# One embedding table of a recommender kept column-wise in SBUF and read by register offsets

### Which function is being tuned?

```python
h = jax.nn.relu(dense @ W0 + b0)
h = jax.nn.relu(h @ W1 + b1)
b_mlp_out = h @ W2 + b2
emb = jax.vmap(lambda tbl, idx: tbl[idx])(emb_tables, emb_indices)   # 26 tables of 6250 x 128
sparse = jnp.transpose(emb, (1, 0, 2))
T = jnp.concatenate([b_mlp_out[:, None, :], sparse], axis=1)
Z = jnp.einsum('bnd,bmd->bnm', T, T)
row, col = jnp.triu_indices(27, k=1)
combined = jnp.concatenate([b_mlp_out, Z[:, row, col]], axis=1)
return combined @ Wp + bp
```

### Which lines change?

Table 24 leaves the gathers. Before the loop it is loaded into SBUF, in space that vecT uses later, turned by TensorE in 50 pieces and evicted by ScalarE and VectorE into "columns" (feature by row). In the loop each of the two engines reads 16 indices at a time into registers, in the first four groups of a tile, and copies one column a sample into vecT. The indices of tables 22, 24 and 25 that are needed across partitions or in one are spread by TensorE from those already loaded; the broadcast load of table 25's indices goes. SyncE's rows come from table 22 instead of 23. Tables 0 to 19 keep their groups of four; 20 to 22 and 23 make the last two groups.

```diff
-    PICKED = TABLES - 1
-    BY_ROW = PICKED - 2
-    PIECES = [(0, 2), (2, 13), (13, PICKED)]
+    BY_COLUMN, BY_PRODUCT = TABLES - 2, TABLES - 1
+    GATHERED = TABLES - 2
+    BY_ROW = GATHERED - 2
+    LOCAL = TABLES - BY_ROW
+    PIECES = [(0, 2), (2, 13), (13, TABLES)]
+    COPY_STEPS = 4
+    ACT_ROWS = 16
+    DVE_ROWS = 16
+    assert COPY_STEPS * (ACT_ROWS + DVE_ROWS) == P
...
+    FIRST_LOADS = -(-AHEAD * SET // LOADED)
+    TURNS = -(-CUTS // GROUP)
...
+        columns = sb("columns", [P, VOCAB])
+        column_parts = columns[:, :].rearrange("d (p c) -> d c p", c=CUTS)
...
+        stage = vecT_all[:, :, :, :].rearrange("p s b n -> p (s b n)")[0:CUT, 0:CUTS * D]\
+            .rearrange("p (c d) -> p c d", d=D)
...
-            sp.dma_start(near_raw, indices[BY_ROW:BY_ROW + 1, :]).then_inc(near_loaded, 16)
-            for k in range(CUT_LOADS):
+
+            def load(dst, n, k, loaded):
                 cuts = slice(k * LOADED, (k + 1) * LOADED)
                 for a, b in ((0, EVEN), (EVEN, CUT)):
-                    sp.dma_start(hot_table[a:b, cuts, :],
-                                 tables[PICKED, :, :].rearrange("(p c) d -> p c d", c=CUTS)[a:b, cuts, :])\
-                        .then_inc(table_loaded[k], 16)
+                    sp.dma_start(dst[a:b, cuts, :],
+                                 tables[n, :, :].rearrange("(p c) d -> p c d", c=CUTS)[a:b, cuts, :])\
+                        .then_inc(loaded[k], 16)
+
+            for k in range(FIRST_LOADS):
+                load(hot_table, BY_PRODUCT, k, table_loaded)
+            for k in range(CUT_LOADS):
+                load(stage, BY_COLUMN, k, stage_loaded)
+            for k in range(FIRST_LOADS, CUT_LOADS):
+                load(hot_table, BY_PRODUCT, k, table_loaded)
...
+            def spread_hot(h, dst):
+                for t in range(4 * h, 4 * h + 4):
+                    mm = pe.matmul(dst[:, (t % 4) * P:(t % 4 + 1) * P],
+                                   local[:, BY_PRODUCT - BY_ROW, t:t + 1].to_broadcast([P, P]), ident[:, :],
+                                   start=True, stop=True)
+                mm.then_inc(idx_turned, 1)
+
+            def turn_idx(n, tiles, dst):
+                for k, t in enumerate(tiles):
+                    mm = pe.matmul(dst[0:1, k * P:(k + 1) * P], local[:, n - BY_ROW, t:t + 1], ident[:, :],
+                                   start=True, stop=True)
+                mm.then_inc(idx_turned, 1)
+
             pe.wait_ge(dense_loaded, 16)
-
-            for t in range(TILES):
-                if t % 4 == 0 and t >= 8:
-                    pe.wait_ge(denseT_copied, t // 4 - 1)
-                mm = pe.matmul(dense_ps[(t // 4) % 2][0:FEATURES, (t % 4) * P:(t % 4 + 1) * P],
-                               dense_sb[:, t, :], ident[:, :], start=True, stop=True)
-                if t % 4 == 3:
-                    mm.then_inc(denseT_done, 1)
+            turn_dense(0)
+            turn_dense(1)
+            pe.wait_ge(local_ready, 1)
+            spread_hot(0, idx_ps[0])
+            turn_idx(BY_ROW, range(1, TILES // 2, 2), idx_ps[1])
+            turn_idx(BY_ROW, range(TILES // 2 + 1, TILES, 2), idx_ps[2])
+            for h in (2, 3):
+                pe.wait_ge(denseT_copied, h - 1)
+                turn_dense(h)
+            for h in (1, 2, 3):
+                spread_hot(h, idx_ps[2 + h])
+            for h in range(4):
+                pe.wait_ge(idx_copied, h + 1)
+                turn_idx(BY_COLUMN, range(4 * h, 4 * h + 4), idx_ps[h])
...
             hot_rows(0, 0, AHEAD * SET)
+            pe.wait_ge(idx_copied, 10)
+            for c in range(CUTS):
+                g, place = c // GROUP, c % GROUP
+                if c % LOADED == 0:
+                    pe.wait_ge(stage_loaded[c // LOADED], 32)
+                if place == 0 and g >= 2:
+                    pe.wait_ge((columns_dve, columns_act)[g % 2], g // 2)
+                mm = pe.transpose(flat_ps[g % 2][:, place * CUT:(place + 1) * CUT], stage[:, c, :],
+                                  ident[0:CUT, 0:CUT])
+                if place == GROUP - 1 or c == CUTS - 1:
+                    mm.then_inc(stage_turned, 1)
             pe.wait_ge(mlp_loaded, MLP_LOADS * 16)
+            pe.wait_ge(columns_dve, (TURNS + 1) // 2)
+            pe.wait_ge(columns_act, TURNS // 2)
...
+                    if ACT_ROWS:
+                        pe.wait_ge(picked_act, SLOTS * i + s + 1)
+                    if DVE_ROWS:
+                        pe.wait_ge(picked_dve, SLOTS * i + s + 1)
...
-            act.dma_start(hot_raw[:, :], indices[PICKED:PICKED + 1, :].to_broadcast([P, BATCH])).then_inc(hot_loaded, 16)
...
+            def copy_hot(h, turn):
+                act.wait_ge(idx_turned, turn + 1)
+                act.activation(hot_row[:, 2 * h:2 * h + 2, :, :].rearrange("q i s p -> q (i s p)"), idx_ps[turn],
+                               ACT.Copy).then_inc(idx_copied, 1)
...
+            for h in range(4):
+                act.wait_ge(idx_turned, h + 7)
+                act.activation(column_idx[:, 2 * h:2 * h + 2, :, :].rearrange("a i s p -> a (i s p)"),
+                               idx_ps[h][0:1, :], ACT.Copy).then_inc(idx_copied, 1)
...
+            for g in range(1, TURNS, 2):
+                act.wait_ge(stage_turned, g + 1)
+                c, m = GROUP * g, min(GROUP, CUTS - GROUP * g)
+                act.activation(column_parts[:, c:c + m, :], flat_ps[1][:, 0:m * CUT].rearrange("d (c p) -> d c p", p=CUT),
+                               ACT.Copy).then_inc(columns_act, 1)
+            act.wait_ge(columns_act, TURNS // 2)
+            act.wait_ge(columns_dve, (TURNS + 1) // 2)
+            act.wait_ge(idx_copied, 10)
...
+                        if ACT_ROWS and k < COPY_STEPS:
+                            first = k * ACT_ROWS
+                            _, picks = nc.values_load_multi_w_load_instructions(
+                                column_idx[:, bass.ds(i, 1), s, first:first + ACT_ROWS].rearrange("a b p -> a (b p)"),
+                                engines=[mybir.EngineType.Activation], min_val=0, max_val=VOCAB - 1,
+                                skip_runtime_bounds_check_because="clamped to the table's rows by VectorE")
+                            for p, pick in enumerate(picks):
+                                made = act.activation(vecT[s][:, first + p, 1 + BY_COLUMN:2 + BY_COLUMN],
+                                                      columns[:, bass.ds(pick, 1)], ACT.Copy)
+                            if k == COPY_STEPS - 1:
+                                made.then_inc(picked_act, 1)
...
+            for g in range(0, TURNS, 2):
+                dve.wait_ge(stage_turned, g + 1)
+                c, m = GROUP * g, min(GROUP, CUTS - GROUP * g)
+                dve.tensor_copy(column_parts[:, c:c + m, :], flat_ps[0][:, 0:m * CUT].rearrange("d (c p) -> d c p", p=CUT))\
+                    .then_inc(columns_dve, 1)
+            dve.wait_ge(idx_copied, 10)
             dve.memset(gram_ps[:, :, :], 0.0).then_inc(gram_zeroed, 1)
+            dve.wait_ge(columns_dve, (TURNS + 1) // 2)
+            dve.wait_ge(columns_act, TURNS // 2)
+            dve.wait_ge(one_ready, 1)
+            dve.wait_ge(hot_zeroed, 1)
...
+                        if DVE_ROWS and k < COPY_STEPS:
+                            first = COPY_STEPS * ACT_ROWS + k * DVE_ROWS
+                            _, picks = nc.values_load_multi_w_load_instructions(
+                                column_idx[:, bass.ds(i, 1), s, first:first + DVE_ROWS].rearrange("a b p -> a (b p)"),
+                                engines=[mybir.EngineType.DVE], min_val=0, max_val=VOCAB - 1,
+                                skip_runtime_bounds_check_because="clamped to the table's rows by this engine")
+                            for p, pick in enumerate(picks):
+                                made = dve.tensor_scalar(vecT[s][:, first + p, 1 + BY_COLUMN:2 + BY_COLUMN],
+                                                         columns[:, bass.ds(pick, 1)], one[:, :], None, ALU.mult)
+                            if k == COPY_STEPS - 1:
+                                made.then_inc(picked_dve, 1)
```

More of the change, by code:

```diff
@@ L73, in group_tables, with group_of, first_of @@
     def group_tables(k):
-        return range(k * GROUP, min(PICKED, (k + 1) * GROUP))
+        return range(k * GROUP, min(GATHERED - 1, (k + 1) * GROUP)) if k < GROUPS - 1 else range(GATHERED - 1, GATHERED)
+    def group_of(n):
+        return n // GROUP if n < GATHERED - 1 else GROUPS - 1
+    def first_of(k):
+        return group_tables(k)[0]
     def pool_tables(s, k):
@@ L93, in recommender_kernel @@
         ident = sb("ident", [P, P])
[L94 to L102, removed]
+        raw_idx = sb("raw_idx", [P, TABLES, TILES], i32)
+        clamped = sb("clamped", [P, TABLES, TILES])
+        table_i = sb("table_i", [P, GATHERED], i32)
+        table = sb("table", [P, GATHERED])
```

(117 more changed lines are left out.)

9 lines of the change are left out of this document (4 added, 5 removed).

### What did one profiled run look like?

How to read it: one execution, slowest core, us unless ns; L and a number is a source line. 1 busy time by engine, 2 the same in 40 slices (tenths; PEclk the granted TensorE clock), 3 DMA queues, 4 the chain that set the end, 5 groups by cost and what they waited for, 6 DMA issues and landing times.

```text
span 510.6 us, 16008 instructions
## 1 busy us (share of the span) xinstructions
PE 439.0 (86%) x5778; PEld 327.1 (64%) x5778; DVE 234.7 (46%) x587; ACT 123.2 (24%) x230; POOL 374.0 (73%) x400
## 2 busy tenths in 40 slices
PE   4579793798989999998989896998789987799966
PEld 2467672477766767686757775686566856567644
DVE  6976252353444526353545343453525525354234
ACT  3002230123322313223312331223213222123221
POOL 6777777777777777777777777777777777777760
PEclk9799997999999999999999999999989999999989
DMA  9984333343434343433334343333433334343330
GB/s 209 247 160 63 53 78 53 56 75 54 75 52 74 54 64 65 73 53 54 73 54 74 54 75 52 75 54 52 74 57 72 54 53 73 54 74 54 74 52 21
DMA packets 23325, 36.83 MB, mean 72 GB/s; under 512 B 11824, under 2 KB 13744, under 8 KB 23183
## 3 DMA queue, kind: packets, MB, share of 16 engines
q0 software_dynamic: 12544, 25.72, 33.7%
q1 hardware_dynamic: 5492, 4.84, 4.2%
q10 hardware_dynamic: 5276, 6.13, 3.8%
HBM read 32.45 MB, written 4.19 MB: 72 GB/s over the span
## 4 chain that ended last, share of the span: by engine, by line
POOL 73%; issue 23%; PE 2%; DMA 1%; POOLq 0%; ACT 0%; DVE 0%; DVEq 0%
POOL rows L256 73%; DMA rows<-in_L_rec_emb_tables_dram,row_idx 1%; PE out_ps L355 1%; PE gram_ps L337 0%; DMA raw_idx<-in_r_emb_indices_dram 0%; PE hot_ps L282 0%; POOLq L80 0%; PE out_ps L342 0%; PE trans_ps L325 0%; ACT out_sb L453 0%; ACT vecT L425 0%; PE pair_ps L350 0%; PE gram_ps L350 0%; DVE row_idx L481 0%; DVE table_plus L477 0%
## 5 line engine op out<-in xcount | busy, mean ns | idle before, releaser
L256 POOL DMA_INDIRECT rows<-in_L_rec_emb_tables_dram,row_idx x392 | 373.1, 952 | 121.3 <-issue 119.2
L282 PE MATMUL hot_ps<-hot,hot_table 125*128 125x256 f32 x850 | 216.6, 394 | 9.1 <-DVE hot L510 9.0
L282 PEld LDWEIGHTS hot_ps<-hot,hot_table 125*128 125x128 f32 x850 | 158.0, 196 | 49.0 <-issue 27.1
L510 DVE TENSOR_SCALAR hot<-hot_row,cut_row 125x256 f32 (+1 forms) x435 | 134.3, 374 | 28.0 <-PE hot_ps L282 27.1
L543 DVE COPY vecT<-trans_ps 128x512 f32<-128x512 f32 (+1 forms) x56 | 59.5, 1062 | 132.8 <-PE trans_ps L325 132.8
L425 ACT ACTIVATE vecT<-trans_ps 128x512 f32<-128x512 f32 (+1 forms) x56 | 60.5, 1079 | 127.5 <-PE trans_ps L325 127.5
L325 PE MATMUL trans_ps<-ident,rows 128*128 128x128 f32 x400 | 64.2, 278 | 23.1 <-DMA rows<-in_L_rec_emb_tables_dram,row_idx 15.4
L337 PE MATMUL gram_ps<-vecT 128*27 128x27 f32 x4096 | 59.5, 194 | 24.0 <-ACT vecT L412 7.6
L325 PEld LDWEIGHTS trans_ps<-ident,rows 128*128 128x128 f32 x400 | 50.2, 142 | 37.8 <-issue 18.4
L337 PEld LDWEIGHTS gram_ps<-vecT 128*27 128x27 f32 x4096 | 48.4, 104 | 38.8 <-issue 21.5
L559 DVE STREAM_TRANSPOSE prod<-gram_ps 128x864 f32<-128x864 f32 x16 | 17.3, 1083 | 74.3 <-PE gram_ps L337 74.3
(11 more groups left out here) (46 smaller groups left out, 113.4 us busy)
## 6 DMA issues: line engine op xcount, KB each, us to landing
rows<-in_L_rec_emb_tables_dram SPq DMA_DIRECT2D x1024, 0.5 KB
rows<-in_L_rec_emb_tables_dram,row_idx POOLq DMA_INDIRECT x392, 2.5
out_dram<-out_sb ACTq DMA_DIRECT2D x16, 256.0 KB, 3.1
hot_table<-in_L_rec_emb_tables_dram SPq DMA_DIRECT2D x5, 560.0 KB
hot_raw<-in_r_emb_indices_dram ACTq DMA_DIRECT2D x1, 1024.0 KB, 9.0
w_sb<-in_L_rec_W_dram ACTq DMA_DIRECT2D x1, 512.0 KB
wp_pair<-in_L_rec_Wp_dram SPq DMA_DIRECT2D x14, 26.0 KB
hot_table<-in_L_rec_emb_tables_dram SPq DMA_DIRECT2D x5, 65.0 KB
```

What stands on the lines that cost most here:

```text
L256: pool.indirect_dma_start(out=rows[s][:, n, :], out_offset=None, in_=table_rows, in_offset=bass.IndirectOffsetOnAxis(ap=row_idx[:, n, t:t ...
L282: mm = pe.matmul(hot_ps[:, 0:SLOTS * P], hot_table[:, c, :], hot[0:CUT, c % (RING * SET), :], start=(c == 0), stop=(c == CUTS - 1))
L510: made = dve.tensor_scalar(hot[0:CUT, (q % RING) * SET + k, :], hot_row[0:CUT, bass.ds(i, 1), :, :].rearrange("q i s p -> q (i s p)"), cut ...
```

### How fast was the old version?

| | |
|---|---|
| time, median of 3 | 513.68 us (512.51 to 514.08) |
| the profiled execution's time | 512.45 us |
| its span | 510.6 us |
| busy: TensorE, VectorE, ScalarE, GpSimd | 439.0, 234.7, 123.2, 374.0 us |
| chain that ended last: GpSimd's gathers, issue | 73%, 23% of the span |
| DMA | 36.83 MB, mean 72 GB/s |

### Did it help?

The edit cost 10.5% of the run time.

The kernel takes 567.37 us (564.27 to 568.96, four runs) against 513.38 us (512.51 to 514.08) before: 1.1045 times as long, 95% interval 1.0991 to 1.1099. One execution further down, the slowest of those with VectorE's copies moved (547.17 us), counts as disturbed and is left out of its ratio. The profiled execution's span grew from 510.6 to 562.0 us. GpSimd is no longer what the end hangs on: in the chain of waits TensorE holds 66%, VectorE 10% with another 4% of its register loads, and the gathers have gone from the list of lines.

The account below looks back on a forecast made before the run. The prediction took GpSimd's gathers to bound the kernel before, and TensorE and ScalarE together to set the step after the change. It summed 46 + 8 x 61.5 + 2 = 540 us, 8 times in 10 between 502 and 585.

Parts of the forecast that it names:

- VectorE taken as cheap and idle: In the loop, VectorE's copies were called cheaper than ScalarE's: 374 ns for 256 columns, and VectorE has idle time.
- the step: One loop step of two tiles: about 61.5 us, set by TensorE and ScalarE together, taken eight times.
- ScalarE's lot: In the loop, 16 one-column copies on ScalarE with their register loads: about 3.8 us in each of four groups.
- That ScalarE's copies delay TensorE: In the loop, TensorE waits for ScalarE's evictions of MLP and transposes, queued behind its copies; no separate size given.
- The start: Ahead of the loop: its beginning moves from 35.1 to near 46 us, and GpSimd loses 11 to 16 us.
- The other side: In the loop, ScalarE's copies hide in idle time and GpSimd stays the bound: 505 us; chance of faster 0.31.

### Why the prediction missed

**The direction.** The forecast was slower, 540 us with a range of 502 to 585; it came out slower, at 567 us. The time lies in the range, but the loss is 54 us where 27 were forecast.

**The main cause.** A step of the loop takes two tiles, slots 0 and 1; VectorE makes the one-hot matrices of table 25 in sets of five. In slot 1 of each step it copies two lots of 16 columns, about 3.2 us each with their register loads, ahead of a one-hot set that TensorE needs next. TensorE waits 4.6 to 4.8 us for it in each step, and over the 4.2 us behind the wait the granted clock is 0.50 (1.2 GHz) in five of the eight steps and 0.59 to 0.66 in the others. With VectorE's copies alone the kernel took 560.2 us, with neither engine's copies 504.0 us. With all copies kept and VectorE's lots moved behind its one-hot sets it took 540.9 us, within the spread the same as with VectorE's copies left out (540.0 us), and TensorE's waits for one-hot sets fell from 39.0 to 2.2 us in all.

**The step that failed: VectorE taken as cheap and idle.** The prediction put the price on ScalarE and let VectorE off, on a mean of 374 ns for 256 columns and on its idle time: it was busy 234.7 of 510.6 us. But that is a mean over the whole span. In slot 1 TensorE takes its one-hot sets in quick succession and the ring of buffers for them holds only two, and there VectorE has none to spare after the change: from 274.9 to 286.8 us of the trace after it stands idle half a microsecond for TensorE and otherwise copies, loads registers, evicts or makes sets. And its lot is the dearer one: two rows of the trace after give the register load of each engine (line, operation, count; shortest, median, longest ns), VectorE's first:

```profile
L649 DVEq TENSOR_LOAD <-column_idx x64: 1096/1101/1357, 48.5 to 541.8; - x64
```

```profile
L532 ACTq TENSOR_LOAD <-column_idx x64: 1012/1024/1403, 45.6 to 542.1; - x64
```

Each load of 16 registers holds its engine 1.0 to 1.1 us. The copies then follow one another every 122 ns on VectorE ((2.03 us - 0.203 us) / 15) and every 99 ns on ScalarE ((1.67 us - 0.192 us) / 15).

**The term that was too small: the step.** It was put at 61.5 us and measured 64.6 us, the mean of seven; over eight steps these 3.1 us make 25 of the 27 us that were missed. The forecast named no wait for VectorE and no fall of the clock behind a wait.

**The term that was too large: ScalarE's lot**, put at 3.8 us from a fixed cost of 0.2 us a copy. By the profile one copy does last 192 ns, but 16 overlap to 1.67 us; with the load a lot takes about 2.7 us. The Trainium skill, page "Vector Engine (DVE) Microarchitecture Reference", section "5.2 Measured stream behaviour on trn2", gives fixed costs after queue overlap of about 98 ns an instruction on ScalarE and 75 ns on VectorE; the 99 ns of ScalarE agree, the 122 ns of VectorE here (with a scalar read from SBUF) don't, and the measurement decides.

**That ScalarE's copies delay TensorE was right.** With VectorE's copies left out the kernel took 540.0 us with a step of 61.9 us, nearly the forecast's 540 and 61.5; this is partly luck, since the lot was put too high and a gap of some 3 us a step (below) was not foreseen. Alone ScalarE's copies cost 36 us over the 504.0 us without either engine's: TensorE waited 2.7 us a step for its eviction late in slot 1 and up to 2.0 us for its first eviction of the MLP in a step. The second wait has that gap behind it. The chain of waits of the kernel after (start, us, what):

```profile
306.29 0.04 ACTq L518
306.33 3.64 issue
309.97 0.05 ACTq L518
310.02 0.05 issue
310.07 0.39 ACT h L509
```

L518 is the head of ScalarE's loop. In each of its seven returns ScalarE does nothing for about 3 to 4 us that the profile can put down to a wait. The gap is absent where ScalarE's copies were left out and present in both runs that kept them with a change to VectorE. The instruction queue moved 80 and 82 packets in the runs with ScalarE's long loop and 43 to 45 in those without, so fetching the loop's instructions anew fits; this is argued, not shown, and VectorE's loop, as long, moved no such packets (45 with VectorE's copies alone). The Trainium skill, page "Runtime: NRT & Kernel Launch", section "Instruction fetch mechanics", says that a taken branch out of the window of instructions at hand forces a fetch before execution goes on; the gap fits that, and no run here isolates it.

**The start: right as a sum, not in its parts.** The loop was forecast for 46 us and began at 44.84 us. GpSimd was to be done with two tiles near 52 us, wait until 68 us, and so lose 11 to 16 us. At the forecast's own 1.256 us a gather the 47 gathers of two tiles take 59 us, and without copies by register GpSimd was done with them at 62.4 us and waited 8.7 us; 3.9 us more came a step later, where the forecast had nothing. The total of 13.3 us lies in the range by luck. The two waits on GpSimd's timeline of that run (start, us, instruction, idle before):

```profile
71.10 0.95 POOL L288 DMA_INDIRECT rows<-in_L_rec_emb_tables_dram,row_idx  x1 [8.72 <-PE trans_ps L395]
133.60 0.95 POOL L288 DMA_INDIRECT rows<-in_L_rec_emb_tables_dram,row_idx  x1 [3.92 <-PE trans_ps L395]
```

**The other side was right as a sum.** Had the copies hidden, the forecast was 505 us with GpSimd as the bound; with both engines' copies by register left out the kernel took 504.0 us. GpSimd's gathers and their issue took 21.8 us less than before, it waited 13.3 us, and the span fell by 8.5 us. The chain of that run still gives TensorE 59% and GpSimd 8%, but the wait at 428 us where it passes from one to the other is 0.30 us, no more than GpSimd's usual issue: the two were near a tie. The gain of the gathers was there, some 10 us net of the waiting; the copies took it and 54 us more.

### What carries over to other kernels?

Idle time of an engine, taken over the whole span, doesn't show that work fits there: look at the stretch in which its results are awaited, and at how many are made ahead (two sets here). Where new work must share an in-order queue with something that another engine waits for, put it behind that; moving three lots gave 26 us without taking any work away. When two engines are late in the same stretch, taking the work from one shows only the difference to the other, so leave out each alone and both together.

### What was not expected of the hardware?

- A copy whose source address comes from a register costs VectorE no more than one from a fixed place: 203 and 206 ns each, 16 of them in 2.0 us either way. What a lot costs is its 16 instructions (2.0 us) and its register load (1.1 us).
- A wait of TensorE costs more than it lasts: behind 4.7 us of waiting six instructions took 2.93 and the next six 2.67 us instead of 1.46 us each, another 2.7 us in one step, with the granted clock at 0.50. Over the eight steps it was 1.5 to 2.8 us. Behind waits of 2.9 us (VectorE's copies without register loads, ScalarE's left out) it was 1.5 to 2.8 us too, in seven steps, and behind waits of 1.1 us it was 0.1 us.
- ScalarE's return to the head of its loop of 128 copies took 3.64 us in one step and 2.9 to 3.7 us in the seven, with no wait that the profile names; VectorE's loop has as many copies and showed no such gap on the chain.
- GpSimd's gathers, in which nothing changed, took 979 ns on average instead of 952, and 949 ns with VectorE's copies left out. From 70 us on, 12 of them took 1.6 to 1.9 us, and each of these began in the second half of a lot of VectorE's copies; in the kernel before none took over 1.08 us there. Why stays open.
